# Expert blocks of 256 rows: streamed split up weights as the stationary side, transposed up product

## What was changed

A block has 256 rows instead of 128, and there are 31 blocks instead of 56. The up weights are the stationary side of the up product (128 x 128 tiles, in five stacked products of high and low parts for each of six tiles) and the 256 transposed rows are the moving side, so the product comes out transposed and goes through the Gelu straight into `hT`, with the bias added by ScalarE. The six transposes of the hidden rows are gone, and the rows are transposed into a stacked form that has its last 64 values twice. The split of the up weights moves into the attention batches, one expert in each, and the parts are stored to a DRAM tensor; each block loads its expert's parts (128 x 2304 float32, 1152 KB) again on the GpSimd queue, into one of two buffers. The down weights are loaded during the last batch instead of after it, and the padding rows are written from two queues instead of one.

```diff
+BR = 2 * P
-REGION = NTOK + P
-NBLK = 2 * NT + E
+REGION = NTOK + BR
+NBLK = (2 * NTOK + E * (BR - 1)) // BR
...
         @block.sync
+            for e in range(E):
+                if e > 0:
+                    sp.wait_ge(s_parts, 16 * e)
+                sp.dma_start(up[:, 1, :].bitcast(F32), WiT[e, 0:P, :]).then_inc(s_raw, 16)
+                for half in range(2):
+                    sp.dma_start(raw_last[64 * half:64 * half + 64, :], WiT[e, P:D, :]).then_inc(s_raw, 16)
+                sp.wait_ge(e_split, 2 * (e + 1))
+                sp.dma_start(up_parts[e].bitcast(F32), up[:].bitcast(F32).rearrange("p s f -> p (s f)")).then_inc(s_parts, 16)
+            sp.wait_ge(w_done, 1)
+            sp.wait_ge(s_parts, 16 * E)
+            sp.dma_start(wd[:], WoT).then_inc(s_down, 16)
             sp.wait_ge(h_done, B * MT)
-            sp.dma_start(wo2[:], WoT).then_inc(s_moew, 16)
...
-            for e in range(E):
-                end = sp.value_load(ends[0:1, e:e + 1], min_val=0, max_val=SLOTS - P)
-                sp.dma_start(xg[bass.ds(end, P), :], pads[:, e, :]).then_inc(s_pads, 16)
+            for e in range(0, E, 2):
+                pad_region(sp, e)
...
         @block.gpsimd
+            def load_weights(n, u):
+                expert = pool.value_load(bex[0:1, bass.ds(n, 1)], min_val=0, max_val=E - 1)
+                pool.dma_start(wu[u][:].rearrange("p s f -> p (s f)"),
+                               up_parts[bass.ds(expert, 1), :, :].rearrange("o p c -> p (o c)")).then_inc(bw_load[u], 16)
+            def scatter_results(n, u):
+                for j in range(2):
+                    pool.wait_ge(b_yw, 2 * n + j + 1)
+                    pool.nop(nofuse=True)
+                    pool.indirect_dma_start(out=out, ..., in_=yv[u][:, j, :], compute_op=ALU.add).then_inc(b_scat[u], 16)
...
             with pool.Fori(0, NBLK // 2) as i:
+                for k in range(2):
+                    n, u = 2 * i + 1 + k, 1 - k
+                    pool.wait_ge(b_h, 3 * n + 3)
+                    pool.nop(nofuse=True)
+                    load_weights(n + 2, u)
+                    pool.wait_ge(b_scat[1 - u], 32 * i + 32)
+                    pool.sem_inc(y_free[1 - u], 1)
+                    scatter_results(n, u)
...
         @block.tensor
+            def block_transpose(n, i, u):
+                pe.wait_ge(b_load[u], 16 * i + 16)
+                pe.wait_ge(b_xev, n + PRIMED)
+                for j in range(2):
+                    pe.transpose(XB[:, j * P:(j + 1) * P], xr[u][:, j, 0:P], ident[:])
+                    pe.transpose(XB[0:64, BR + j * P:BR + (j + 1) * P], xr[u][:, j, P:D], ident[:])
+                    last = pe.matmul(XB[64:P, BR + j * P:BR + (j + 1) * P], xr[u][:, j, P:D], ident[:], start=True, stop=True)
+                last.then_inc(b_x, 1)
+            def hidden(n, i, u):
+                pe.wait_ge(b_xev, n + 1 + PRIMED)
+                pe.wait_ge(bw_load[u], 16 * i + 16)
+                for q in range(FT // 2):
+                    if not (isinstance(n, int) and n == 0):
+                        pe.wait_ge(b_g, 3 * n + q - 2)
+                    for c in range(2):
+                        f = 2 * q + c
+                        for k, (w_, x_, kt) in enumerate(STACKED):      # five products
+                            last = pe.matmul(HB[q][:, c * BR:(c + 1) * BR], wu[u][:, w_, f * P:(f + 1) * P], xT[u][x_][:, kt, :],
+                                             start=k == 0, stop=k == len(STACKED) - 1)
+                    last.then_inc(b_h, 1)
+            def expert_rows(n, u):
+                expert = pe.value_load(bex[0:1, bass.ds(n, 1)], min_val=0, max_val=E - 1)
+                for j in range(2):
+                    pe.wait_ge(b_yev, 2 * n + j + PRIMED)
+                    for f in range(FT):
+                        if j == 0 and f % 2 == 0:
+                            pe.wait_ge(b_g, 3 * n + f // 2 + 1)
+                        last = pe.matmul(YB[j][:, 0:D], hT[u][:, f, j * P:(j + 1) * P],
+                                         wd[:, bass.ds(expert * FT + f, 1), :].rearrange("p o d -> p (o d)"),
+                                         start=f == 0, stop=f == FT - 1)
+                    last.then_inc(b_y, 1)
...
             with pe.Fori(0, NBLK // 2) as i:
                 for u in range(2):
                     n = 2 * i + u
-                    for f in range(2):
-                        for j in range(3):
-                            last = pe.transpose(TT[f][:, j * P:(j + 1) * P], hs[:, (3 * f + j) * P:(3 * f + j + 1) * P], ident[:])
-                    block_transpose(n + 2, u)
-                    hidden(n + 1, 1 - u, ex[u + 1])
-                    for j in range(FT):
-                        last = pe.matmul(YB[u][:, 0:D], hT[:, j, :], wo2[:, bass.ds(ex[u] * FT + j, 1), :].rearrange("p o d -> p (o d)"),
-                                         start=j == 0, stop=j == FT - 1)
+                    hidden(n + 1, i + u, 1 - u)
+                    block_transpose(n + 2, i + 1, u)
+                    expert_rows(n, u)
...
         @block.scalar
+            def expert_high(e):                    # in batch e, after the first head pair's transposes
+                act.wait_ge(s_raw, 48 * e + 48)
+                act.activation(up[:, 0, :], up[:, 1, :].bitcast(F32), ACT.Copy).then_inc(e_high, 1)
+                act.activation(up[:, 2, :], raw_last[:], ACT.Copy).then_inc(e_high, 1)
...
+                        last = act.activation(hT[u][:, f, :], bank[q][:, c * BR:(c + 1) * BR], ACT.Gelu, bias=bi_t[:, bass.ds(expert * FT + f, 1)])
...
         @block.vector
+            def expert_low(e, part):               # in batch e, ahead of the copies of the values
+                dve.wait_ge(e_high, 2 * e + part + 1)
+                low = dve.tensor_tensor(up[:, 1, :], up[:, 1, :].bitcast(F32), up[:, 0, :].bitcast(F32), ALU.subtract)   # part 0
+                low.then_inc(e_split, 1)
...
             r = B - 1
             route_norm(B, r)
-            up_weights_low(range(0, 5))
             route_rows(r)
-            up_weights_low(range(5, 10))
...
             route_slots(B, r, total=True)
-            up_weights_low(range(10, 14))
             step(dve.tensor_copy(ends[:], nxt[0:1, :]), r)
             dve.engine_nop().then_inc(r_end, 1)
```

More of the change, by code:

```diff
@@ L33 @@
 FT = F // P
-FH = F // 2
-REGION = NTOK + P
-NBLK = 2 * NT + E
-NBLK_LOADED = NBLK + 4
-SPARE = NBLK_LOADED - 2 * NT
-SLOTS = E * REGION + SPARE * P
+BR = 2 * P
+REGION = NTOK + BR
+NBLK = (2 * NTOK + E * (BR - 1)) // BR
+NBLK_LOADED = NBLK + 2
+SLOTS = E * REGION + BR
 ROW = D + 2
@@ L166, in fused_layer_kernel @@
         brow = sb(ctx, "brow", [1, NBLK_LOADED], I32)
+        bo_bc = sb(ctx, "bo_bc", [P, E * D])
+        bi_t = sb(ctx, "bi_t", [P, E * FT])
         tk = ExitStack()
@@ L217, in fused_layer_kernel @@
         ends = sb(ro, "ends", [1, E], I32)
-        pads = sb(ro, "pads", [P, E, ROW])
+        pads = sb(ro, "pads", [P, 2, ROW])
         bcmp = sb(ro, "bcmp", [1, NBLK_LOADED, E])
         bexf = sb(ro, "bexf", [1, NBLK_LOADED])
+        mo = ExitStack()
+        wu = [sb(mo, f"wu{u}", [P, 3, F], F32R) for u in range(2)]
+        xr = [sb(mo, f"xr{u}", [P, 2, ROW]) for u in range(2)]
+        dst = [sb(mo, f"dst{u}", [P, 2, 2]) for u in range(2)]
+        dst_next = [sb(mo, f"dst_next{u}", [P, 2, 2]) for u in range(2)]
+        xT = [[sb(mo, f"xT{u}{s}", [P, 2, BR], F32R) for s in range(2)] for u in range(2)]
+        hT = [sb(mo, f"hT{u}", [P, FT, BR]) for u in range(2)]
+        yv = [sb(mo, f"yv{u}", [P, 2, D]) for u in range(2)]
+        mo.close()
         at = ExitStack()
-        xnb = sb(at, "xnb", [P, MT, 2 * P])
-        xb = [sb(at, f"xb{s}", [P, 2, SEQ], F32R) for s in range(2)]
         qT = [[sb(at, f"qT{i}{s}", [P, SEQ], F32R) for s in range(2)] for i in range(2)]
@@ L235, in fused_layer_kernel @@
         wot = sb(at, "wot", [P, NPAIR, D])
-        wq = sb(at, "wq", [P, 3, 3 * DI], F32R)
         v = sb(at, "v", [P, MT, DI])
         oT = sb(at, "oT", [P, NPAIR, SEQ])
-        at.close()
[L245 to L256, removed]
+        xnb = sb(at, "xnb", [P, MT, 2 * P])
+        xb = [sb(at, f"xb{s}", [P, 2, SEQ], F32R) for s in range(2)]
+        pw = ExitStack()
+        wq = sb(pw, "wq", [P, 3, 3 * DI], F32R)
+        raw_last = sb(pw, "raw_last", [P, F])
+        up = sb(pw, "up", [P, 3, F], F32R)
+        pw.close()
+        wd = sb(at, "wd", [P, E * FT, D])
+        at.close()
         ro.close()
@@ L343, in _ @@
             sp.dma_start(pads[:], pad_rows).then_inc(s_rpad, 16)
-            sp.dma_start(wi[0:KH, :, :], WiT).then_inc(s_upw, 16)
-            sp.dma_start(wi[KH:KH + 1, 1, :], bi).then_inc(s_upw, 16)
-            sp.dma_start(xg[E * REGION:SLOTS, :], spare_rows).then_inc(s_xginit, 16)
+            sp.dma_start(xg[E * REGION:SLOTS, :].rearrange("(p j) r -> p j r", p=P), pad_rows).then_inc(s_xginit, 16)
```

(191 more changed lines are left out.)

54 lines of the change are left out of this document (23 added, 31 removed).

## What the kernel has to compute

```python
xf = _layernorm(h).reshape(-1, 192)                       # 3072 tokens
router_logits = einsum('th,eh->te', xf, Wr)               # 8 experts
topk_vals, topk_idx = top_k(router_logits, 2)
routing_weights = softmax(topk_vals)
hid = gelu(einsum('th,efh->etf', xf, Wi) + bi[:, None, :])     # Wi (8, 768, 192)
expert_out = einsum('etf,ehf->eth', hid, Wo) + bo[:, None, :]  # Wo (8, 192, 768)
h = h + einsum('tk,tkh->th', routing_weights, expert_out of the 2 chosen experts)
```

## The kernel as it stood

| what | us |
|---|---|
| median of 3 runs | 957.9 |
| profiled execution, own time | 957.6 |
| profiled execution, span of its instructions | 955.7 |
| TensorE matmul busy | 841.0 (88%) |
| TensorE weight load busy | 704.6 (74%) |
| VectorE busy | 579.9 (61%) |
| ScalarE busy | 440.7 (46%) |
| GpSimd busy | 321.7 (34%) |
| 720 to 945 us of the span: TensorE busy, DMA share, data moved | 223.52 of 225, 27%, 40 GB/s |
| 640 to 690 us of the span: TensorE busy, mean granted clock | 29.70 of 50, 0.74 |

### Its profile

How to read it: one execution, slowest core, us unless ns; L and a number is a source line. 1 busy time by engine, 2 the same in 40 slices (tenths; PEclk the granted TensorE clock), 3 DMA queues, 4 the chain that set the end, 5 groups by cost and what they waited for, 6 DMA issues and landing times.

```text
span 955.7 us, 19718 instructions
## 1 busy us (share of the span) xinstructions
PE 841.0 (88%) x5458; PEld 704.6 (74%) x5459; DVE 579.9 (61%) x1607; ACT 440.7 (46%) x1207; POOL 321.7 (34%) x364
## 2 busy tenths in 40 slices
PE   3558999999999999999999999823999999999994
PEld 1347668768667777677686677522999999999994
DVE  0357875885785877868758857473445444444542
ACT  1316674764764755746747747351222222222221
POOL 6732322233334243243334233332233332333332
PEclk9979999999999999999999999955999999999997
DMA  6419000000000000000000000092222222222221
GB/s 155 107 34 246 9 1 2 1 14 12 0 25 0 0 25 0 0 25 0 0 25 0 0 26 2 26 334 71 34 41 39 39 41 37 41 41 41 38 41 21
DMA packets 29245, 38.13 MB, mean 40 GB/s; under 512 B 5490, under 2 KB 27091, under 8 KB 28627
## 3 DMA queue, kind: packets, MB, share of 16 engines
q1 hardware_dynamic: 17444, 26.35, 9.8%
q0 software_dynamic: 11776, 11.46, 7.7%
HBM read 24.27 MB, written 14.62 MB: 41 GB/s over the span
## 4 chain that ended last, share of the span: by engine, by line
PE 65%; DVE 12%; issue 8%; ACT 7%; POOL 5%; SPq 1%; DMA 1%; DVEq 0%; ACTq 0%; POOLq 0%
PE bank L768 13%; PE sbank L802 11%; PE bank L619 7%; PE sbank L599 7%; PE bank L587 5%; PE bank L627 5%; ACT pr L876 4%; PE bank L578 4%; PE bank L610 4%; PE bank L793 4%; POOL g L402 3%; DVE pr L1192 3%; DVE nmax L1178 3%; DVE kT L1091 2%; PE sbank L756 1%
## 5 line engine op out<-in xcount | busy, mean ns | idle before, releaser
L452 POOL TENSOR_SCALAR pr<-pr,rinv 128x384 f32<-128x384 f32 x96 | 118.5, 1245 | 310.2 <-DVE rinv L1182 298.1
L876 ACT ACTIVATE pr<-sbank,nmax 128x384 f32<-128x384 f32 x288 | 165.1, 585 | 72.3 <-DVE nmax L1178 72.0
L486 POOL DMA_INDIRECT out<-yv,dst x56 | 87.1, 1555 | 208.4 <-DVE yv L1390 193.8
L1178 DVE TENSOR_REDUCE nmax<-sbank 128x2 f32<-128x768 f32 x144 | 133.3, 953 | 16.7 <-PE sbank L599 11.7
L768 PE MATMUL bank<-wih,xT 96*128 x456 | 132.4, 351 | 0.4 <-issue 0.4
L610 PE MATMUL bank<-ident,pr 128*128 128x128 f32 x864 | 112.5, 276 | 18.7 <-DVE kT L1091 17.9
L610 PEld LDWEIGHTS bank<-ident,pr 128*128 128x128 f32 x864 | 96.2, 141 | 32.3 <-DVE kT L1091 28.8
L802 PE MATMUL sbank<-wo,hT 128*128 x672 | 118.4, 326 | 0.0
L587 PE MATMUL bank<-xb,wq 128*128 128x384 f32 x480 | 110.0, 361 | 1.6 <-DVE xb L1075 1.3
L802 PEld LDWEIGHTS sbank<-wo,hT 128*128 128x128 f32 x672 | 111.3, 189 | 0.0
L1387 DVE TENSOR_TENSOR yv<-sbank,bo_bc 128x192 f32<-128x192 f32 x56 | 20.0, 358 | 142.6 <-PE sbank L802 142.6
(11 more groups left out here) (161 smaller groups left out, 1161.9 us busy)
## 6 DMA issues: line engine op xcount, KB each, us to landing
xr<-routed_rows SPq DMA_DIRECT2D x58, 97.0 KB, 1.9
wi<-in_WiT SPq DMA_DIRECT2D x1, 4608.0 KB
wo<-in_WoT SPq DMA_DIRECT2D x1, 4608.0 KB, 16.0
out<-h SPq DMA_DIRECT2D x1, 2304.0 KB, 21.9
routed_rows<-in_spare_rows SPq DMA_DIRECT2D x1, 1164.0 KB, 28.8
oT<-in_wqkv SPq DMA_DIRECT2D x1, 1152.0 KB, 9.9
v<-in_wqkv SPq DMA_DIRECT2D x2, 576.0 KB, 14.1
out<-yv,dst POOLq DMA_INDIRECT x56, 3.5
```

Source lines behind the costliest of these rows:

```text
L452: pool.tensor_scalar(pr[p % 2][:, hd, 0, :], pr[p % 2][:, hd, 0, :], rinv[:, p % 2, 0, hd:hd + 1], None, ALU.mult).then_inc(p_norm, 1)
L486: pool.indirect_dma_start(out=out, out_offset=bass.IndirectOffsetOnAxis(ap=dst[u][:, 0:1].bitcast(I32), axis=0), in_=yv[u][:], in_offset=N ...
L876: act.activation(pr[p % 2][:, hd, m, :], sbank[:, half + hd, 0:SEQ], ACT.Exp, bias=nmax[:, p % 2, m, hd:hd + 1], accum_out=rsum[:, p % 2, ...
L1178: dve.tensor_reduce(nmax[:, p % 2, m, :], sbank[:, half:half + 2, 0:SEQ], AX_X, ALU.max, negate=True).then_inc(s_max, 1)
```

## A guess before measuring

The prediction took TensorE to bound the kernel in the block loop. From 958 us it took 16 us for TensorE's work and 8 us for the start, added 2 us for the batches and 8 us of stall: 944 us, range 927 to 970.

## Measured

Run time went up by 2.6%.

The changed kernel takes 982.07 us (median, 981.19 to 984.58) against 957.76 us: 2.57% slower, ratio 1.0257 with a 95% interval of 1.0238 to 1.0276. The profiled execution's span grew from 955.7 to 982.6 us, by 26.9 us; it was the slowest of the four runs, so its stretches add up to 2.6 us more than the medians differ. Three marks divide it: the end of attention (VectorE's last addition into h), the start of the first up product, and the end of the span.

The account below looks back on a forecast made before the run.

Parts of the forecast that it names:

- the stall: Block loop: TensorE waits for weights loaded behind the scatter on GpSimd's queue, about 0.25 us per block, 8 us in all.
- The sum: Whole kernel: 958 - 16 - 8 + 2 + 8 = 944 us, 14 us below the kernel before.
- TensorE's own work: Block loop: 8.4 us per block, 31 blocks in 260 us against 276 us before, 16 us less.
- the start of the blocks: Ahead of the loop: the first up product, at 662 us before, comes about 8 us sooner.
- the batches: Attention batches: split copies fall mostly where ScalarE and VectorE have slack; 2 us charged for all.
- the size of the landing: Weight loads in the loop: 1152 KB land in about 4 us, perhaps 6 us with other traffic.
- The way that the prediction named for a slower time: Block loop: loads land 8 us after issue, 10.2 us per block, kernel near 990 us; chance of slower 0.26.
- The up product: TensorE, each block: 30 products of 256 columns at 0.12 us each, 3.6 us together.
- the row transposes: TensorE, each block: eight passes of 0.11 us, 0.9 us.
- the down product: TensorE, each block: costs twice 1.95 us.
- The 3.5 us of splitting: Chain ahead of the block loop: 3.5 us of splitting go, part of the 8 us sooner start.

## Looking back

### Why the prediction was wrong

The main cause of the slower time is that TensorE waits for the weights of each block, since their load is issued on GpSimd's queue behind the scatter of an earlier block's results. With the loads moved to SyncE's queue, right after the up product that frees the buffer, and the same bytes per block, the kernel took 960.35 instead of 982.07 us and TensorE waited for no weights: 21.7 us for the late issue. (The loads also landed sooner there, in 6.2 instead of 6.9 us in the median, but with 13.9 us from issue to use the longest landing of the changed kernel, 9.9 us, would have been in time too.) The stretch from the first up product to the end was 24.7 us shorter in the profiled executions.

The other terms failed too, and without the stall the kernel was still no faster than before. The sum went down by 14 us and the profiled execution up by 26.9 us, 40.9 us apart: 16.7 us are the stall (24.7 us where 8 were forecast), 10.7 us TensorE's own work (5.3 us saved where 16 were forecast), 11.1 us the start of the blocks (3.1 us later where 8 us sooner was forecast) and 2.4 us the batches (4.4 us where 2 were charged).

**The stall.** The prediction saw that GpSimd issues the load for a later block only behind the scatter of a block's results, and gave this 0.25 us per block, 8 us in all. From the end of a down product to the landing of the weights that its scatter holds up it counted 8 to 10 us, against 8.4 us until they are needed. The trace has 9.7 us: 3.2 us to the issue, where 3 to 4 were forecast, and 6.5 us to the landing. The failing step is the size of the landing, "about 4 us, perhaps 6 us with other traffic": it was 6.9 us in the median and up to 9.9, while stores of the same 1152 KB in the batches, with the DMA engines 11% busy, landed in 4.2 us. A block then took 9.79 us, and 8.89 us once the wait was gone: 0.90 us per block, not 0.25. Part of it shows in no wait: an up product behind a wait takes 3.7 to 3.8 us instead of 3.4 to 3.5. The way that the prediction named for a slower time, each load landing 8 us after its issue and two blocks in 8.4 + 4 + 8 = 20.4 us, is what happened, with 19.6 us for two blocks.

The Trainium skill, page "DMA: Bandwidth & Descriptors", section "Anatomy of one DMA — SWDGE (gpsimd) path", gives a transfer as about 2.0 us and its bytes over 436 GB/s, an estimate of 4.7 us for 1152 KB by that page. The measured 6.9 us, with the DMA engines 64% busy, is longer; the measurement decides.

**TensorE's own work.** The forecast was 8.4 us per block, 260 us in 31 blocks, 16 us less than before. Without any wait for weights a block took 8.89 us, 276 us in all, the same 276 us as 56 blocks of 4.93 us; what this stretch gained even so, 5.3 us, lies by this difference at its two ends. The up product was sized right (30 products in 3.53 us, forecast 3.6). The step that failed is the row transposes, eight passes at 0.11 us, 0.9 us: in the chain they took 1.32 us, and the down product behind them 4.10 us where twice 1.95 us were forecast. The rate of 0.11 us came from a run of transposes alone. Here two of the six operations are products of 64 columns into the last 64 partitions, of two passes each, and the timeline shows the weight loads idle for 0.20 us before and 0.17 us after each of them, the last of these ahead of the down product. With the loads early and both products put behind the four transposes, the passes took 1.02 us, a block 8.55 us and the kernel 949.28 us, 1% faster than before. That is where the gain went: 0.49 us more than forecast in 31 blocks are 15 us.

On this the Trainium skill, page "TensorEngine Tiling (Array Packing)", section "Key Properties", says that changing the tiling mode drains TensorE. The trace agrees in so far as gaps of 0.20 and 0.17 us stand at each change to these products and back, and two pairs of them became one when the products were grouped. Transposes of 64 columns, which stand beside transposes of 128, show no gap, and the down product behind such a product does; whether it is the columns, the partitions written or the mode of the transposes that changes there, the runs don't tell apart.

**The start of the blocks.** The prediction had the first up product 8 us sooner. The 3.5 us of splitting did go from the chain, and it is no longer padding that ends last. But the start came 7.5 us later: 4.4 us because attention ended later, and 3.1 us in the stretch between. The sum left out two things. The first two weight loads, 2304 KB, share the DMA engines with the last scatter of rows and the load of the first rows, which landed in 6.81 us. With all later loads of weights left out, sending these two at the end of attention let the rows land in 2.71 instead of 5.94 us, and the kernel took 955.87 instead of 960.66 us: 4.8 us for this collision. Even then the first up product started 2.7 us later than before (664.67 against 661.95). And the rows of two blocks are transposed one after the other ahead of the first up product, at the lower of the two clock levels, 1.2 GHz (granted clock 0.50, after an idle stretch of 20.3 us; 0.50 and 18.3 us before). With 16 passes where there were 4, this took 6.7 us (662.75 to 669.45) instead of 2.7 us (659.23 to 661.95).

**The batches.** 2 us were charged for the split there; attention ended 4.4 us later, and 3.5 us of it went away when the split was left out. With that alone the kernel still took 983.7 us, with runs from 977.92 to 984.6, while TensorE waited longer for weights (19.7 instead of 16.4 us in the same stretch). What the 3.5 us are worth in the whole kernel is not shown.

### What to carry to other kernels

When a load is put on the queue of an engine that also waits for results, write down the ring that this closes (freed buffer, waits ahead of the issue in program order, issue, landing, use) and compare it with the time for all its blocks; a margin of one or two microseconds against a landing time that was never seen under that traffic is none. Here SyncE, which scatters no results, could issue the same load 0.2 us after its buffer was free, where GpSimd issued it 8.6 us after. And the rate of a run of equal products did not hold for a short mixed run of products of different kinds: read or measure the changes between them.

### What the runs showed of the hardware that was not expected

Before and after float32 products of 64 columns into the last 64 partitions the weight loads stood idle for 0.20 and 0.17 us, also where a float32 product of 128 columns followed, and taking away one pair of these gaps per block saved 0.34 us of 8.89. Up products of 256 moving columns with a new 128 x 128 stationary tile each ran at 0.118 us apiece (3.53 us for 30). Loads of 1152 KB took 6.2 to 6.9 us in the loop, where stores of as many bytes in the batches took 4.2 us, yet 172 against 44 GB/s in the loop left TensorE's block at 8.89 us. The granted clock stayed at 1.00 through the loop of the changed kernel with waits of up to 2.2 us in it; in the run without the split, with waits as long, it fell to a mean of 0.81 between 915 and 924 us and the up product there took 5.30 instead of 3.8 us.
